# A decoder layer with SiLU as one function, its product on GpSimd, and expert 3 on other PSUM banks

**Profiler page.** One profiled execution on the slowest core, in us unless ns is written; L12 is line 12 of the kernel. 1 busy time (PEld: TensorE's weight loads), 2 busy tenths in 40 slices (PEclk: granted clock), 3 DMA queues, 4 the chain that ended last, 5 costly groups with the idle time before them and its releaser, 6 DMA issues.

```text
span 228.1 us, 3471 instructions
## 1 busy us (share of the span) xinstructions
PE 164.3 (72%) x944; PEld 113.7 (50%) x944; DVE 201.0 (88%) x420; ACT 158.7 (70%) x352; POOL 158.4 (69%) x163
## 2 busy tenths in 40 slices
PE   4788588579966957784766684866857978677763
PEld 1346265457644746563644553744624555354331
DVE  2758999999999989999999999999999997896671
ACT  3339897999998587758792876876546888554341
POOL 5110588979998899979999998798424451841552
PEclk9999999999997799997699997699999999979999
DMA  6993823734825623564353355400000000020003
GB/s 161 324 370 107 222 97 111 158 105 113 226 62 161 184 92 108 174 176 92 101 142 102 127 115 164 96 0 0 0 1 3 0 0 3 0 69 3 0 0 118
DMA packets 15108, 23.29 MB, mean 102 GB/s; under 512 B 1136, under 2 KB 6640, under 8 KB 15088
## 3 DMA queue, kind: packets, MB, share of 16 engines
q1 hardware_dynamic: 13792, 21.92, 34.1%
q10 hardware_dynamic: 1296, 1.15, 1.5%
HBM read 21.88 MB, written 1.18 MB: 101 GB/s over the span
## 4 chain that ended last, share of the span: by engine, by line
DVE 42%; issue 20%; PE 18%; ACT 9%; POOL 8%; DMA 1%; POOLq 0%; DVEq 0%; SPq 0%; ACTq 0%
DVE hid L1092 7%; DVE prod L1103 5%; DVE hid_sb L1092 5%; POOL drive L340 4%; DVE am L1037 3%; DVE w L1261 3%; PE pF L245 3%; DVE tf L1268 2%; PE pY L770 2%; PE pY L970 2%; PE pF L902 2%; PE pA L734 2%; DVE st L1011 2%; PE pA L245 2%; DVE wmax L1037 1%
## 5 line engine op out<-in xcount | busy, mean ns | idle before, releaser
L340 POOL TENSOR_TENSOR drive<-du,bc 128x512 f32<-128x512 f32 x64 | 79.8, 1275 | 6.3 <-DMA bc<-bc_dram 3.9
L486 ACT ACTIVATE pD<-delta,negA 128x255 f32<-128x255 f32 x128 | 54.6, 467 | 10.2 <-DVE hid L1092 6.6
L1092 DVE TENSOR_TENSOR_SCAN hid<-pD,drive 128x512 f32<-128x512 f32 x40 | 48.9, 1223 | 2.7 <-ACT pD L486 0.7
L770 PE MATMUL pY<-ident,prod 128*128 128x128 f32 x256 | 38.0, 301 | 8.8 <-POOL prod L378 5.8
L970 PE MATMUL pY<-zero 128*128 128x512 bf16 x140 | 41.0, 417 | 1.1 <-POOL zero L297 1.1
L770 PEld LDWEIGHTS pY<-ident,prod 128*128 128x128 f32 x256 | 33.5, 157 | 14.4 <-issue 8.3
L378 POOL TENSOR_TENSOR prod<-hid_sb,bc 128x512 f32<-128x512 f32 x24 | 30.4, 1276 | 3.6 <-DVE hid_sb L1092 2.9
L1092 DVE TENSOR_TENSOR_SCAN hid_sb<-pD,drive 128x512 f32<-128x512 f32 x24 | 28.9, 1204 | 0.3 <-ACT pD L486 0.3
L365 POOL TENSOR_TENSOR w<-w 128x352 f32<-128x352 f32 x16 | 15.9, 1008 | 17.0 <-DVE w L1261 17.0
L1103 DVE TENSOR_TENSOR prod<-hid,bc 128x512 f32<-128x512 f32 x40 | 27.2, 679 | 0.6 <-PE pY L770 0.2
L325 POOL TENSOR_TENSOR rstd<-ve,mhalf 128x2 f32<-128x2 f32 x12 | 8.4, 702 | 19.1 <-ACT ve L662 19.1
(11 more groups left out here) (160 smaller groups left out, 344.5 us busy)
## 6 DMA issues: line engine op xcount, KB each, us to landing
bc<-bc_dram SPq DMA_DIRECT2D x32, 512.0 KB, 4.9
w<-w_gate_up SPq DMA_DIRECT2D x1, 1408.0 KB, 8.9
x_sb<-x SPq DMA_DIRECT2D x4, 256.0 KB, 4.0
fs_t<-w_in_t SPq DMA_DIRECT2D x1, 1024.0 KB, 11.7
out<-x_sb ACTq DMA_DIRECT2D x8, 128.0 KB, 1.8
w<-w_down SPq DMA_DIRECT2D x1, 704.0 KB, 10.3
ctx_t<-w_out_t SPq DMA_DIRECT2D x1, 512.0 KB, 11.9
xproj<-xproj_t SPq DMA_DIRECT2D x1, 160.0 KB, 2.5
```

Source lines behind the costliest of these rows:

```text
L340: pool.tensor_tensor(drive[:, s % 2, h], du[:, b, h].unsqueeze(1).to_broadcast([P, SPS, T]), bc[:, g % 4, 0].rearrange("p (n t) -> p n t", ...
L486: act.activation(decay[:, h, n, 1:T], delta[:, b, h, 1:T], ACT.Exp, scale=negA[:, h, k:k + 1]).then_inc(S["decay_ready"], 1)
L770: ins = pe.matmul(pY[:, j, h * P:(h + 1) * P], prod[:, s % 2, h, n, j * P:(j + 1) * P], ident[:], start=(s + n + h + j == 0), stop=False, ...
L1092: dve.tensor_tensor_scan(hid_sb[:, k % 2] if pooled(s, h) else hid, decay[:, h].rearrange("p n t -> p (n t)"), drive[:, s % 2, h].rearrang ...
```

**Timings so far.**

- measured time, two runs: 230.0 and 233.68 us, median 231.84
- profiled execution, its own time: 229.88 us
- its span: 228.1 us
- VectorE busy: 201.0 us (88%)
- TensorE, ScalarE, GpSimd busy: 164.3, 158.7, 158.4 us
- VectorE, one product of 128x512 (L1103): 679 ns
- chain that ended last, by engine: VectorE 42%, issue 20%, TensorE 18%, ScalarE 9%, GpSimd 8%

**Reference program.**

```python
def smooth_quant_linear(x, w):                     # EPS 1e-6, QMAX 127
    s = sqrt(maximum(max(abs(x), axis=0), EPS) / maximum(max(abs(w), axis=0), EPS))
    xs, ws = x / s, w * s
    x_scale = maximum(max(abs(xs), axis=-1), EPS) / QMAX
    w_scale = maximum(max(abs(ws), axis=-1), EPS) / QMAX
    return round(xs / x_scale) @ round(ws / w_scale).T * x_scale * w_scale.T

def sublayer1(x):        # selective state space: conv of 4 taps, 16 states
    u = conv(x) + conv_b
    dt, Bm, Cm = split(u @ xproj_w.T)
    delta = softplus(dt @ dtproj_w.T + dtproj_b)
    h[t] = exp(delta[t] * A) * h[t - 1] + delta[t] * Bm[t] * u[t]
    return sum(h * Cm) + u * D_skip

def sublayer2(x, guw, dw):                         # expert b works on batch b
    gate, up = split(smooth_quant_linear(x, guw))  # guw 256 x 256
    return smooth_quant_linear(silu(gate) * up, dw)    # dw 256 x 128

def sublayer3(x):                                  # inner width 704
    gate, up = split(quantised(x) @ quantised(w_gate_up).T)
    return quantised(silu(gate) * up) @ quantised(w_down).T

x = x + sublayer1(norm(x)); x = x + sublayer2(norm(x)); x = x + sublayer3(norm(x))
```

**Modification.**

- Feed-forward: ScalarE computes SiLU in one instruction. Its product with up is one instruction of 704 columns, on GpSimd for batches 0 to 2 and on VectorE for batch 3.
- Experts 2 and 3 use SiLU as well, which leaves one VectorE instruction for the product; experts 0 and 1 keep tanh.
- The third norm's rounding starts from mean minus x. The factor 1/sqrt(var) enters the scale afterwards (`full3`), so the shift before the norm and the small products `hx` and `k3` are gone. ScalarE centres batches 0 to 2, VectorE batch 3.
- For batch 3, the addition after the expert and the two last additions are on VectorE and no longer on GpSimd.
- Expert 3 uses the bank pair of the first sublayer's sums (`hid` and `pY`).
- The orders of all engines are redone, and with them the places of the filler products of TensorE. After the last of the first sublayer's sums most fillers write to the bank of the former experts.

```diff
-            def gated3(b, j, c):
-                pool.wait_ge(S["gf_ready"], 4 * b + 2 * j + c + 1)
-                up = gf[:, j, 1, c * CH:(c + 1) * CH]
-                pool.tensor_tensor(up, up, gf[:, j, 0, c * CH:(c + 1) * CH], ALU.mult).then_inc(S["gated_ready"], 1)
+            def multiply3(b, j):
+                pool.wait_ge(S["tf_ready"], JT * b + j + 1)
+                pool.tensor_tensor(tf[:, j], tf[:, j], gf[:, j, 1], ALU.mult).then_inc(S["pf_ready"], 1)
...
+        def bank(b, k):
+            if b < NB - 1:
+                return pA[:, k]
+            return flat(pY) if k else hid
...
-                act.activation(tf[:, j], gf[:, j, 0], ACT.Tanh, scale=hx[:, b, j:j + 1]).then_inc(S["tf_ready"], 1)
+                act.activation(tf[:, j], gf[:, j, 0], ACT.Silu, scale=sc3[:, b, j:j + 1]).then_inc(S["tf_ready"], 1)
...
+            def centre3(b):
+                act.wait_ge(S["mv2"], JT * (b + 1))
...
+                    act.activation(y3[:, j], x_sb[:, b, j], ACT.Identity, scale=-1.0, bias=mv[2][:, j, 0:1]).then_inc(S["y3_ready"], 1)
...
-            def open3(b, j):
-                dve.wait_ge(S["tf_ready"], JT * b + j + 1)
-                dve.wait_ge(S["gated_ready"], 4 * b + 2 * j + 2)
-                dve.scalar_tensor_tensor(tf[:, j], tf[:, j], 1.0, gf[:, j, 1], ALU.add, ALU.mult).then_inc(S["pf_ready"], 1)
+            def multiply3(b, j):
+                dve.wait_ge(S["tf_ready"], JT * b + j + 1)
+                dve.tensor_tensor(tf[:, j], tf[:, j], gf[:, j, 1], ALU.mult).then_inc(S["pf_last"], 1)
...
-                dve.reciprocal(rc3[:], sc3[:]).then_inc(S["rc3_ready"], 1)
-                for j in range(JT):
-                    dve.tensor_scalar(hx[:, b, j:j + 1], sc3[:, j:j + 1], 0.5, None, ALU.mult).then_inc(S["hx_ready"], 1)
-                for j in range(JT):
-                    dve.tensor_scalar(k3[:, b, j:j + 1], sc3[:, j:j + 1], 0.5, sc3[:, j:j + 1], ALU.mult, ALU.mult).then_inc(S["k3_ready"], 1)
+                dve.reciprocal(rc3[:], ce3[:]).then_inc(S["rc3_ready"], 1)
+            def full3(b):
+                dve.wait_ge(S["am3c_ready"], JT * (b + 1))
+                dve.wait_ge(S["rstd2"], b + 1)
+                for j in range(JT):
+                    dve.tensor_scalar(sc3[:, b, j:j + 1], ce3[:, j:j + 1], rstd[2][:, j:j + 1], 1.0, ALU.mult, ALU.mult).then_inc(S["sc3_ready"], 1)
...
+            def residual2(b):
+                dve.wait_ge(S["t1_ready"], JT * (b + 1))
+                dve.tensor_tensor(x_sb[:, b], x_sb[:, b], t1[:], ALU.add).then_inc(S["x2_ready"], 1)
+            def final(b, j):
+                dve.wait_ge(S["t2_ready"], JT * b + j + 1)
+                dve.tensor_tensor(x_sb[:, b, j], x_sb[:, b, j], t2[:, j], ALU.add).then_inc(S["o_last"], 1)
```

More of the change, by code:

```diff
@@ L116, in decoder_layer @@
         ve = [sb(f"ve{k}", [P, JT]) for k in range(3)]
-        nmr = [sb(f"nmr{k}", [P, JT]) for k in range(3)]
+        nmr = [sb(f"nmr{k}", [P, JT]) for k in range(2)]
         rstd = [sb(f"rstd{k}", [P, JT]) for k in range(3)]
@@ L191, in ffn_pair, with product_ready @@
             return pD if b == 1 or b == NB - 1 and k else pF
+        def product_ready(engine, b, j):
+            if b < 3:
+                engine.wait_ge(S["pf_ready"], JT * b + j + 1)
+            else:
+                engine.wait_ge(S["pf_last"], JT * (b - 3) + j + 1)
         def flat(pair):
@@ L388, in _ @@
[L388 to L397, removed]
@@ new lines, in _ @@
+            drive_step(0, 5, 1); drive_step(0, 6, 0); weigh(0, 4, 1); drive_step(0, 6, 1); drive_step(0, 7, 0)
+            weigh(0, 5, 1); drive_step(0, 7, 1); weigh(0, 6, 1); prep_du(1); drive_step(1, 0, 0)
+            drive_step(1, 0, 1); drive_step(1, 1, 0); drive_step(1, 1, 1); drive_step(1, 2, 0); weigh(1, 0, 1)
+            weigh(1, 1, 1); drive_step(1, 2, 1); rsqrt(1, 0); drive_step(1, 3, 0); drive_step(1, 3, 1)
+            drive_step(1, 4, 0); drive_step(1, 4, 1); weigh(1, 2, 1); drive_step(1, 5, 0); drive_step(1, 5, 1)
@@ new lines, in _ @@
+            smooth1(0); weigh(1, 4, 1); drive_step(1, 6, 0); drive_step(1, 6, 1); weigh(1, 5, 1)
+            drive_step(1, 7, 0); drive_step(1, 7, 1); weigh(1, 6, 1); prep_du(2); drive_step(2, 0, 0)
+            drive_step(2, 0, 1); drive_step(2, 1, 0); drive_step(2, 1, 1); weigh(2, 0, 1); drive_step(2, 2, 0)
+            drive_step(2, 2, 1); drive_step(2, 3, 0); weigh(2, 1, 1); rsqrt(1, 1); drive_step(2, 3, 1)
+            drive_step(2, 4, 0); drive_step(2, 4, 1); weigh(2, 2, 1); smooth1(1); smooth2(0); drive_step(2, 5, 0)
@@ new lines, in _ @@
+            drive_step(2, 5, 1); drive_step(2, 6, 0); weigh(2, 4, 1); weigh(2, 5, 1); drive_step(2, 6, 1)
+            drive_step(2, 7, 0); drive_step(2, 7, 1); prep_du(3); residual2(0); weigh(2, 6, 1)
+            drive_step(3, 0, 0); drive_step(3, 0, 1); drive_step(3, 1, 0); drive_step(3, 1, 1)
+            drive_step(3, 2, 0); drive_step(3, 2, 1); drive_step(3, 3, 0); weigh(3, 0, 1); weigh(3, 1, 1)
+            rsqrt(1, 2); smooth2(1); drive_step(3, 3, 1); rsqrt(2, 0); drive_step(3, 4, 0); weigh(3, 2, 1)
@@ new lines, in _ @@
+            smooth1(2); drive_step(3, 4, 1); drive_step(3, 5, 0); drive_step(3, 5, 1); drive_step(3, 6, 0)
+            drive_step(3, 6, 1); drive_step(3, 7, 0); drive_step(3, 7, 1); weigh(3, 4, 1); residual2(1)
+            weigh(3, 5, 1); weigh(3, 6, 1); multiply3(0, 0); smooth2(2); rsqrt(2, 1); rsqrt(1, 3); multiply3(0, 1)
+            smooth1(3); multiply3(1, 0); final(0, 0); residual2(2); multiply3(1, 1); rsqrt(2, 2); smooth2(3)
+            multiply3(2, 0); multiply3(2, 1); final(0, 1); final(1, 0); final(1, 1); rsqrt(2, 3); final(2, 0)
@@ L410, in _ @@
+            final(2, 1)
         @block.scalar
@@ L450, in store_out @@
             def store_out(b, j):
-                act.wait_ge(S["o_ready"], JT * b + j + 1)
+                if b < NB - 1:
+                    act.wait_ge(S["o_ready"], JT * b + j + 1)
+                else:
+                    act.wait_ge(S["o_last"], j + 1)
                 act.dma_start(out[b, j * P:(j + 1) * P], x_sb[:, b, j]).then_inc(S[f"stored{j}"], 16)
@@ L537, in unmagic2 @@
                 act.wait_ge(S["q2_turned"], b + 1)
-                act.activation(adq[:].rearrange("p k t -> p (k t)"), pA[:, 0], ACT.Copy, bias=-MAGIC).then_inc(S["adq_ready"], 1)
+                if b > 0:
+                    act.wait_ge(S["o_mm"], b)
+                act.activation(adq[:].rearrange("p k t -> p (k t)"), bank(b, 0), ACT.Copy, bias=-MAGIC).then_inc(S["adq_ready"], 1)
             def out_dbc(b):
@@ L703, in _ @@
-            store_out(3, 1)
+            var_eps(0, 0); diagonals(0); var_eps(0, 1); prep_out(0); prep_norm(1); prep_out(1); var_eps(0, 2)
+            prep_dt(0); prep_norm(2); prep_abs(0); prep_relu(0); prep_exp(0); prep_ln(0); var_eps(0, 3)
+            prep_u(1, 0); prep_u(1, 1); decay_step(0, 0, 0); decay_step(0, 0, 1); round_w1(0); prep_out(2)
+            prep_dt(1); round_w1(1); round_w1(2); round_w1(3); round_w1(4); round_w1(5); prep_relu(1)
+            decay_step(0, 1, 0); round_w1(6); prep_abs(1); decay_step(0, 1, 1); store_bc(1); prep_exp(1)
@@ new lines, in _ @@
+            prep_u(2, 0); prep_u(2, 1); decay_step(0, 2, 0); decay_step(0, 2, 1); prep_norm(3)
+            decay_step(0, 3, 0); decay_step(0, 3, 1); prep_ln(1); prep_dt(2); decay_step(0, 4, 0)
+            decay_step(0, 4, 1); prep_out(3); prep_relu(2); decay_step(0, 5, 0); decay_step(0, 5, 1); round_w1(7)
+            decay_step(0, 6, 0); prep_u(3, 0); prep_u(3, 1); store_bc(2); decay_step(0, 6, 1); decay_step(0, 7, 0)
+            prep_dt(3); decay_step(0, 7, 1); decay_step(1, 0, 0); prep_abs(2); prep_exp(2); prep_relu(3)
@@ new lines, in _ @@
+            prep_abs(3); decay_step(1, 0, 1); prep_exp(3); decay_step(1, 1, 0); decay_step(1, 1, 1)
+            decay_step(1, 2, 0); prep_ln(2); prep_ln(3); var_eps(1, 0); decay_step(1, 2, 1); decay_step(1, 3, 0)
+            norm2(0); decay_step(1, 3, 1); w1_group(0, 0); decay_step(1, 4, 0); decay_step(1, 4, 1); round_w1(8)
+            round_w1(9); round_w1(10); decay_step(1, 5, 0); decay_step(1, 5, 1); decay_step(1, 6, 0)
+            scale_x(0, 0); scale_x(0, 1); scale_w(0, 0); scale_w(0, 1); decay_step(1, 6, 1); decay_step(1, 7, 0)
@@ new lines, in _ @@
+            w1_group(0, 1); w1_group(0, 2); decay_step(1, 7, 1); w1_group(1, 0); w1_group(1, 1)
+            decay_step(2, 0, 0); round_w2(0); w1_group(1, 2); quant1x(0); decay_step(2, 0, 1); decay_step(2, 1, 0)
+            decay_step(2, 1, 1); decay_step(2, 2, 0); round_w2(1); quant1w(0); unmagic1x(0); unmagic1w(0)
+            decay_step(2, 2, 1); decay_step(2, 3, 0); var_eps(1, 1); w2_group(0, 0); decay_step(2, 3, 1)
+            out_xbc(0); w2_group(0, 1); norm2(1); w2_group(1, 0); gate1(0); w2_group(1, 1); decay_step(2, 4, 0)
@@ new lines, in _ @@
+            decay_step(2, 4, 1); decay_step(2, 5, 0); smooth_a(0); decay_step(2, 5, 1); scale_ctx(0)
```

(109 more changed lines are left out.)

257 lines of the change are left out of this document (80 added, 177 removed).

**Predicted.** VectorE was taken to bound the kernel from the feed-forward layer's start. Counting 5 of 8 us removed there plus 2.2 us at the end gave 7.2 us off a profiled 229.9 us; 223 us expected, between 218.5 and 228.

**Outcome.** Faster: a run takes 4.7% less time than it did.

| | before | after |
|---|---|---|
| measured time, median | 231.2 us (228.3 to 233.68, 10 runs) | 220.72 us (217.67 to 222.05, 11 runs) |
| ratio | | 0.9529, 95% interval 0.947 to 0.9588 |
| span of the profiled execution | 228.1 us | 218.1 us |
| VectorE busy | 201.0 us | 193.1 us |
| GpSimd busy | 158.4 us | 148.6 us |

The forecast was 223 us, between 218.5 and 228. VectorE lost 7.9 us of work and the span 10.0 us.

What follows compares the result with a forecast made beforehand.

Steps and rivals of the forecast that it cites:

- VectorE bounds the kernel, and some 8 us leave it: From the feed-forward layer's start: VectorE busy 29.66 of 30 us (150 to 180 us); the change removes 8 us from it.
- An instruction taken off VectorE shortens the span by nearly its length up to 180 us and by half afterwards, so 5 of the 8 us count: VectorE before 205 us: removed work shortens the span nearly fully up to 180 us, perhaps half after; 5 us counted.
- GpSimd's product of about 2 us: Feed-forward, batches 0 to 2: one double-width GpSimd product replaces two of 1.0 us, one more microsecond of latency than VectorE needed.
- The end gives 2.2 us, all of it on the path: End, batch 3: faster addition, centring 1.25 us earlier without waiting for the power, last addition 0.3 to 0.4 us less.
- SiLU leaves the rest of the chain at the end alone: Chain at the end: SiLU in place of tanh changes nothing else there; no time was added or taken off.
- The way to the other side: the freed time turns into waits: Feed-forward: products hang on GpSimd, row maximum waits; 8 us become waits plus a microsecond or two, 232 us; slower: 0.05.

**Why the prediction was right, and which step of it failed.**

The forecast of 223 us held: 220.72 us were measured, inside the range of 218.5 to 228, and with the chance of 0.73 on faster.

**The main cause.** The time fell by 4.7% because about 8 us of work left VectorE and because a new order filled that time at once; neither gains anything that can be measured without the other. All of the new work in the old order took 229.7 us (ratio 0.9973, interval 0.9907 to 1.004). The new order with tanh and its joining passes back took 232.54 us (1.0093). Both together take 220.72 us (0.9529). The kernel before was held by two limits at the same time. VectorE was nearly full (51.98 of 55 us busy between 150 and 205 us), and a chain through experts 2 and 3 ran beside it, 38.5 us from expert 2's unscaling to the statistics of the third norm of batch 3. With the new work in the old order that chain stayed at 38.5 us, and VectorE, with 7.8 us less to do in this stretch, idled 7.8 us more. The new order starts the chain 6.8 us earlier; on VectorE it puts, among other things, feed-forward work of batch 0 and the last addition of the first sublayer behind it, and on ScalarE it finishes expert 2's rounded input ahead of the first SiLU (156.64 us, in the kernel before 160.24). With tanh and its joining passes the chain then stretches to 44.1 us and the gain is gone; with the lighter work it takes 37.2 us.

TensorE's granted clock differs between the kernels too, but it isn't the cause. Among runs whose mean granted clock was 0.953 to 0.961 the kernel before took 226.96 to 230.12 us, the new work in the old order 226.61 to 230.12 us and the kernel after 217.67 to 221.12 us. For tanh in the new order the comparison is made lower, at 0.938 to 0.948: 229.91 to 232.24 us, against 221.2 to 222.05 us after the change.

**VectorE bounds the kernel, and some 8 us leave it.** Right: its busy time fell from 201.0 to 193.1 us.

**An instruction taken off VectorE shortens the span by nearly its length up to 180 us and by half afterwards, so 5 of the 8 us count.** This is the step that failed. It read the removal alone as the cause, from a busy share of 99%. In the old order the removal is worth nothing that can be measured. In the new order it is worth more than was counted: the statistics of batch 3 came 8.1 us earlier, 7.5 us without the 0.6 us of the addition that the forecast put with the end, where 5 us were counted. A busy share shows that VectorE is one limit; it doesn't show that the next one lies well below it. The new orders were given no price at all, though without them the time doesn't move. The forecast came near although its sum left out what lets the removal count.

**GpSimd's product of about 2 us.** It is 1.68 us. The 2 us were twice the mean of the half product, 1.01 us, which holds halves stretched to 1.58 us; the median half took 0.93 us. With the six products on VectorE and the rest as after the change the kernel took 224.28 us, so having them on GpSimd is worth 3.6 us by the medians, out of about 5.3 us of VectorE's time.

**The end gives 2.2 us, all of it on the path.** Right in kind, and somewhat too small. With batch 3's additions and the wait for the power back on GpSimd the kernel took 223.51 us, 2.8 us more; its trace shows a wait of 1.21 us for GpSimd's addition and one of 1.20 us for the power. Some of the 2.8 us can be the granted clock, which was 0.77 in that trace between 205 and 210 us.

**SiLU leaves the rest of the chain at the end alone.** Right for the end: SiLU takes 0.88 us there, as tanh did, and nothing is loaded. But the sum had no term for the first SiLU of batch 0, which is preceded by a load of its function table, 1.28 us. The chain that ended last runs through it, and with the new work in the old order the load stands ahead of expert 2's rounding on ScalarE and delays it by 1.2 us. The Trainium skill, in "ScalarE activation tables: per-element evaluation and per-set limits", section "What a function is on this engine", puts two functions of different sets one load of 1283 ns apart; the trace agrees, with 1283 ns. From there on it is the only load: no exponential or tanh comes after it, and the later copies need none. The Trainium skill, in "ScalarE: Activation LUTs", section "Table sets: the hidden batching unit", says that the cheap functions are in every set, and the trace agrees, with no further load up to the end.

**The way to the other side: the freed time turns into waits.** This was priced at 232 us, with the reason that each product hangs on GpSimd. It is what happened with the new work in the old order (229.7 us), and mostly for another reason: of 7.8 us of new idle time on VectorE 1.5 us were waits for GpSimd's product, and most of the rest were waits for TensorE and ScalarE. The chain that ended last does run through two of the products there, 1.68 us each.

**The banks of expert 3.** The forecast gave them no share, and none can be measured: with expert 3 on the shared banks the kernel took 220.88 us.

What stays open: which engine's order does most. The orders of all engines were exchanged together, and no run exchanged one alone. Each half was also tried in one placement only: another order for tanh and its joining passes, or small moves in the old order, might keep some of the gain.

**What to carry to other kernels.**

Where an engine is nearly always busy and a chain of dependent work runs beside it, measure both from the same starting instruction before pricing a removal: the freed time is worth something only if the chain can start earlier or get shorter. Change the work and the order together, and test each alone, since two halves that each show nothing (0.9973 and 1.0093) can make 0.9529. The last, serial stage is another matter: there the waits could be added up from rows beforehand, 2.2 us forecast and 2.8 us measured.

**What the runs showed of the hardware.**

VectorE and GpSimd slow each other in some of their operations on SBUF, where these overlap in time. The joining pass of 128x704 takes 0.88 us by itself. In the timeline of the kernel with tanh in the new order it took 1.57 and 1.27 us beside GpSimd:

```profile
211.63 2.76 POOL L378 TENSOR_TENSOR w<-w 128x352 f32<-128x352 f32 x3 [4.52 <-DVE w L1311]
213.57 1.57 DVE L1318 SCALAR_TENSOR_TENSOR tf<-tf,w 128x704 f32<-128x704 f32 x1 [0.19 <-POOL w L378]
215.86 0.87 DVE L1070 TENSOR_REDUCE am<-tf 128x1 f32<-128x704 f32 x1
216.02 0.93 POOL L378 TENSOR_TENSOR w<-w 128x352 f32<-128x352 f32 x1 [1.63 <-DVE w L1311]
216.91 2.05 POOL L383 TENSOR_TENSOR x_sb<-x_sb,t 128x256 f32<-128x256 f32 x2
217.10 1.27 DVE L1318 SCALAR_TENSOR_TENSOR tf<-tf,w 128x704 f32<-128x704 f32 x1
```

GpSimd's two additions took 2.05 us there, and 1.41 us elsewhere. The lengths fit one engine waiting for what is left of the other's operation: at 213.57 us 0.82 us of GpSimd's products were left, and the pass took 0.69 us longer than alone; at 217.10 us 0.53 us of its first addition were left, and the pass took 0.39 us longer; the second addition, begun during that pass, took 1.37 us in place of 0.72 and ended 0.59 us after it. The Trainium skill, "SBUF — State Buffer", section "Who interferes with whom", says that a VectorE instruction with two SBUF inputs contends with GpSimd instructions that read SBUF; the trace agrees, with these lengths. The same section of the Trainium skill says that `tensor_reduce` never contends on this chip; the trace agrees, as the row maximum at 215.86 us took 0.87 us beside GpSimd's product, its usual length. An operation with one tensor input was stretched too: with the end put back, the centring took 1.01 us beside GpSimd's addition, and 0.62 us after the change. How much of the gain comes from fewer such overlaps was not measured alone.

One instruction of twice the width is cheaper on GpSimd than two: 1.68 us for 704 columns, against two of 0.93 us for 352 (the median, in the kernel before).
